# Small head pairs spread over three stages of the attention, and VectorE's order from a clock that counts blocks

### Which function is being tuned?

```python
# x: (8, 4096, 1024)
xn = _layernorm(x)
kqv = xn @ W_kqv.T                       # 16 heads of 64 features
score = einsum('bhsd,bhnd->bhsn', q, k) / sqrt(1024) + slope[h] * (n - s)
s = softmax(score) @ v                   # slope[h] = 2 ** (-(h + 1) / 2)
out = xn                                 # three cycles of a coupling network
for _ in range(3):
    tf = sigmoid(gelu(gelu(gelu(out@w1+b1)@w2+b2)@w3+b3)@w4+b4)
    out = out + (0.1 + 0.2 * (0.7 * gf + 0.3 * tf - 0.5) * 2) * twist(out)
x = x + s * silu(out)
```

### What was edited?

The order of the pairs and the stages that interleave them are new. A stage now also holds a shift for each pair: in the third stage pair 1 runs four chunks behind, and its last four chunks run in the fourth stage. The list of VectorE is made from cumulative blocks (plus 0.25 for each group) instead of 8 for each round of two groups, with other costs for the entries. Buffers are placed anew for the new order, and two waits are renumbered. The jobs, their groups and every instruction of a job are as before.

```diff
-PAIRS = [5, 7, 6, 3, 4, 2, 1, 0]
-STAGES = [(0,), (1,), (2, 3), (4, 5, 6, 7)]
-BEFORE = {4: 0, 6: 1, 7: 1}
+PAIRS = [5, 7, 2, 6, 3, 1, 4, 0]
+STAGES = [((0, 0),), ((1, 0), (2, 0)), ((3, 0), (4, 0), (5, 4)), ((6, 0), (5, -12), (7, 0))]
+BEFORE = {6: 0, 5: 1, 7: 1}
...
-            for c, i in [(c, i) for c in range(NQ) for i in stage]:
+            for c, i in [(n - d, i) for n in range(NQ) for i, d in stage if 0 <= n - d < NQ]:
...
+        through = [0.0]
+        for _, _, blocks in self.groups:
+            through.append(through[-1] + len(blocks) + 0.25)
...
-            for k, op in enumerate(self.pe[len(self.pe) - len(scores) - len(products) - len(work):]):
+            for op in self.pe[len(self.pe) - len(scores) - len(products) - len(work):]:
                 if op[0] == "AV" and self.last[self.groups[op[1]][:2]] == op[1]:
-                    urgent.append((8 * r + k, ("O", self.jno[self.groups[op[1]][:2]])))
+                    urgent.append((through[op[1] + 1], 2, ("O", self.jno[self.groups[op[1]][:2]])))
                 if op[0] == "W" and op[2] == 3:
-                    urgent.append((8 * r + k, ("W", op[1])))
+                    urgent.append((through[max(min(2 * r - 2, n), 0)], 3, ("W", op[1])))
...
-        free, made, taken = 0, 0, 0
-        for when, op in urgent:
+        free, made, taken = 0.0, 0, 0
+        for when, cost, op in urgent:
             while made < taken and (when - free >= 8 or op == ("O", made + NACC)):
                 self.dve.append(("N", made))
                 made += 1
-                free += 8
+                free += 9
             self.dve.append(op)
-            free = max(free, when) + 3
+            free = max(free, when) + cost
             taken += op[0] == "O"
...
-        weight_columns(2)
-        weight_columns(3)
+        for i in (2, 3, 4):
+            weight_columns(i)
...
-            if i > 3:
+            if i > 4:
                 weight_columns(i)
...
-            if first_unit.get(r) in (3, 5):
+            if first_unit.get(r) in (2, 4):
```

More of the change, by code:

```diff
@@ L236, in build_program @@
     KT0 = [N0P[p] // 4 * 4 for p in PAIRS]
-    q_at = (64, 109.25, 141.5, 192.5, 64, 206.25, 109.25, 119.5)
-    k_at = (72, 117.25, 149.5, 172, 72, 94.25, 117.25, 127.5)
-    v_at = (80, 125.25, 184.25, 200.5, 80, 96.25, 118.25, 128.5)
+    q_at = (64, 109.25, 206.25, 141.5, 192.5, 109.25, 64, 119.5)
+    k_at = (72, 117.25, 94.25, 149.5, 172, 117.25, 72, 127.5)
+    v_at = (80, 125.25, 96.25, 184.25, 200.5, 118.25, 80, 128.5)
     QT = [at(f"QT{i}", [128, S], BF16, q_at[i]) for i in range(NP)]
```

### What does the profiler show before the change?

How to read it: one execution, slowest core, us unless ns; L and a number is a source line. 1 busy time by engine, 2 the same in 40 slices (tenths; PEclk the granted TensorE clock), 3 DMA queues, 4 the chain that set the end, 5 groups by cost and what they waited for, 6 DMA issues and landing times.

```text
span 1582.7 us, 49473 instructions; the slowest of 8 cores (1570.1 to 1582.7 us)
## 1 busy us (share of the span) xinstructions
PE 1382.3 (87%) x18222; PEld 946.9 (60%) x18394; DVE 788.9 (50%) x1863; ACT 1335.9 (84%) x2009; POOL 50.1 (3%) x104
## 2 busy tenths in 40 slices
PE   1787799999999976999999999999999999887775
PEld 1575688888888863556654465544456554444443
DVE  3774778878787954222222222223232233555666
ACT  1355688889898938999999999999999999877884
POOL 2331000000000000000000000000000000000000
PEclk9998999999999997999999999999999999988996
DMA  8742022231312154111111102111112211333443
GB/s 184 207 160 61 1 89 74 68 94 55 108 55 83 38 136 112 51 32 32 45 33 32 32 23 46 33 41 52 42 53 61 64 43 50 94 102 101 112 115 111
DMA packets 122391, 115.58 MB, mean 73 GB/s; under 512 B 8368, under 2 KB 106928, under 8 KB 121776
## 3 DMA queue, kind: packets, MB, share of 16 engines
q1 hardware_dynamic: 118848, 101.26, 21.4%
q0 software_dynamic: 3312, 11.14, 4.5%
HBM read 89.96 MB, written 33.55 MB: 78 GB/s over the span
## 4 chain that ended last, share of the span: by engine, by line
PE 74%; DVE 8%; issue 6%; DMA 5%; ACT 3%; DVEq 3%; POOL 0%; SPq 0%; ACTq 0%; POOLq 0%
PE PS L742 19%; PE PS L760 18%; PE PS L508 13%; PE PS L524 10%; PE PS L608 7%; DMA XT<-x 3%; PE PS L603 3%; DVE ACC L1370 2%; PE PS L536 2%; ACT PB L872 2%; DVE SST L1388 2%; DMA XF<-x 2%; DVEq L1377 1%; DVEq L1390 1%; PE PS L478 1%
## 5 line engine op out<-in xcount | busy, mean ns | idle before, releaser
L872 ACT ACTIVATE PB<-PS 128x1024 bf16<-128x1024 f32 (+2 forms) x1088 | 909.9, 1074 | 47.9 <-PE PS L742 43.2
L742 PE MATMUL PS<-QT,KT 64*128 64x256 bf16 x3888 | 378.1, 276 | 37.1 <-ACT PB L872 19.1
L760 PEld LDWEIGHTS PS<-VB,PB 128*128 128x128 bf16 x7776 | 279.7, 98 | 208.9 <-issue 208.7
L760 PE MATMUL PS<-VB,PB 128*128 128x66 bf16 x7776 | 350.8, 195 | 59.0 <-DVE ACC L1370 57.2
L742 PEld LDWEIGHTS PS<-QT,KT 64*128 64x128 bf16 x3888 | 149.3, 95 | 263.7 <-issue 236.6
L508 PE MATMUL PS<-XB,W 128*128 128x256 bf16 x1536 | 208.8, 277 | 0.0
L524 PE MATMUL PS<-H,W 128*128 128x256 bf16 x1536 | 182.1, 276 | 10.4 <-ACT H L797 9.6
L524 PEld LDWEIGHTS PS<-H,W 128*128 128x128 bf16 x1536 | 150.0, 99 | 33.0 <-issue 14.6
L1370 DVE COPY ACC<-PS 128x264 f32<-128x264 f32 x128 | 55.1, 431 | 222.8 <-PE PS L760 222.1
L508 PEld LDWEIGHTS PS<-XB,W 128*128 128x128 bf16 x1536 | 150.8, 100 | 18.9
L608 PE MATMUL PS<-XB,WQ 128*128 128x512 bf16 x398 | 131.9, 392 | 17.4 <-DVE VB L1220 9.4
(11 more groups left out here) (98 smaller groups left out, 1214.1 us busy)
## 6 DMA issues: line engine op xcount, KB each, us to landing
XT<-x SPq DMA_DIRECT2D x32, 512.0 KB, 5.5
XF<-x SPq DMA_DIRECT2D x32, 512.0 KB, 7.1
g_s<-TY SPq DMA_DIRECT2D x32, 512.0 KB, 3.9
GS<-g_s SPq DMA_DIRECT2D x128, 128.0 KB, 2.6
XS<-x SPq DMA_DIRECT2D x128, 128.0 KB, 2.7
out<-SST SPq DMA_DIRECT2D x128, 128.0 KB, 1.9
WKV<-wkv POOLq DMA_DIRECT2D x8, 512.0 KB, 6.9
W<-w POOLq DMA_DIRECT2D x1, 2048.0 KB, 19.0
```

The lines of the kernel that those rows point to most:

```text
L742: x = TE.matmul(BANK[2 * (g % 3) + b % 2][:, (b // 2) * 256:(b // 2 + 1) * 256], KT[i][hh * 64:(hh + 1) * 64, (nt - KT0[i]) * 128:(nt - KT ...
L760: x = TE.matmul(BANK[6][:, (2 * hh + j) * VW:(2 * hh + j + 1) * VW], PB[g % NPB][:, col_of(b) + j * 128:col_of(b) + (j + 1) * 128], vbv[i] ...
L872: x = SE.activation(out=dst[:, k, t], in_=src[:, k, t], func=AF.Exp, bias=-MARGIN, scale=1.0 / 32.0)
```

### What were the times without the change?

| | before |
|---|---|
| median of 3 runs | 1587.29 us |
| profiled execution: its time / span of the slowest core | 1584.19 / 1582.7 us |
| TensorE (PE) busy | 1382.3 us (87%) |
| ScalarE (ACT) busy | 1335.9 us (84%) |
| VectorE (DVE) busy | 788.9 us (50%) |
| exponentials, all sizes (L872) | 1088 instructions, 909.9 us, mean 1074 ns |
| granted TensorE clock of the slowest core | 0.964 |

### Did it help?

The kernel now needs 3.0% less time.

The changed kernel takes 1536.35 us (median of 6 runs), beside 1584.4 us for the kernel before in the same rounds: a ratio of 0.9699 (95% interval 0.9683 to 0.9715), 3.0% faster. The forecast was 1550 us, in a range of 1535 to 1569.

A forecast was written before the change was run, and what follows sets the result against it. ScalarE's exponentials bound mid-attention; in the last stage ScalarE idled 62.1 us as copies stood behind finishes. 62.1 - 8 - 14 - 3 gave 37 us less than 1587: 1550 us, range 1535 to 1569.

The forecast's parts named there:

- The main cause: Last stage: copies stand behind finishes, 2.29 us after the copy before; TensorE waits 46.2 us, ScalarE idles 62.1 us.
- only idle time is won: Moved jobs' exponentials take as long in their new stages, so the gain comes only from ScalarE's 62.1 us idle.
- fewer jobs beside the long one: Last stage: 28 of 64 jobs leave; pair 4 with one short job gives VectorE about 9 us for 4.6 us.
- sets finishes into gaps measured in blocks: VectorE's list: the change places finishes in gaps counted in blocks; named with the gain, given no size.
- The term for the tail: End of the kernel: of the tail's 21.1 us of ScalarE idle time, 14 us would be left.
- 8 us left ahead of the tail: Before 1540 us: of 41.0 us of ScalarE idle time, 8 us would be left.
- 3 us of new stalls: Earlier stages: 3 us added for new stalls at job ends.
- The feared stalls: Full earlier stages: 1.5 us at each of 28 moved jobs, 42 us, giving 1596 us; slower by over 2%: 0.03.
- a further delay: Last stage: TensorE's clock sinks to 0.81 and 0.65 in two stretches, delaying scores further; no time given.

### Why was the prediction right?

**The main cause is shown.** In the last stage of the kernel before, a chunk of queries had four jobs, three of them short. A finish is VectorE's division, gating and addition of x for a job that has ended; it takes 1.95 us, and such finishes stood ahead of the copies that free the one bank of value products. From 1350 us on TensorE waited 42.5 us for those copies, scores came late, and ScalarE idled for 62.2 us from 700 us on. The change leaves it 16.8 us. One such wait in the timeline before: the product starts only after the copy, for which it has waited 1.52 us (start, length, what, wait):

```profile
1411.60 0.43 DVE L1370 COPY ACC<-PS 128x264 f32<-128x264 f32 x1
...
1412.17 0.41 PE L760 MATMUL PS<-VB,PB 128*128 128x66 bf16 x8 [1.52 <-DVE ACC L1370]
```

Leaving four multiplications out of each finish, in the old stages and the old order, gave a kernel 2.8% faster than before, against 3.0% for the change (ratio 0.9717 against 0.9699), and brought the idle time down to 19.4 us. The Trainium skill, page "PSUM — Partial Sum Buffer", section on bank collisions, says that TensorE must not write a bank while another engine reads it. The trace fits that, since the kernel makes TensorE wait: in these lines the new job's first product starts 0.57 us after the start of a copy of 0.43 us. No run lets the two overlap.

**The step "only idle time is won" held.** The prediction said that the exponentials take as long in the stages they move to. ScalarE's idle time fell by 45.5 us of the 49.8 us between the spans; 4.3 us came from its busy time, which had not been forecast and is not explained.

**The step "fewer jobs beside the long one" held, and it is room as well as order.** Of a chunk's three short jobs the change leaves one beside the long job, so that VectorE has time between copies. A finish takes 1.95 us, and with ScalarE full the long job's copy comes 6.35 us after the short job's. With the old stages and a list that ran all four finishes (7.8 us) beside the long job, no short copy stood behind a finish, and the time was still 1.0015 of before: the long job's copy waited instead, and TensorE 2.37 us for it in the chunk shown. With only pair 1 put back into the last stage, three finishes (5.85 us) about fit beside a long job, and the order of the list then decided: 1575.9 us with finishes ahead of 23 short copies, 1550.5 us with none (two executions; ScalarE idled 29.0 us). Moving pair 1 away as well gave the remaining 14 us of the 39.6 between 1575.9 and 1536.35. The prediction gave pair 4 and one short job 9 us; in the changed kernel their long copies stand 7.4 us apart, still more than the 4.8 us that VectorE needs for two finishes and two copies.

**The half of the change that retimes the list brought nothing.** VectorE's list is made by a clock that counts blocks of keys instead of rounds. With the old count in the new stages the ratio was 0.9702 against 0.9699: both make the same list from job 44 of the 128 on. With the new count in the old stages the kernel was 0.5% slower. The prediction counted "sets finishes into gaps measured in blocks" as part of the gain, without a term of its own; that part is refuted. The new clock charges 9 blocks for a finish, and in the old stages that keeps the backlog of copies at its limit of four, where each finish is forced ahead of the next copy. The charge itself is no exaggeration: ScalarE's 1024-wide exponentials, four blocks each, end 0.92 us apart where it is full (326 in 299.7 us, from 800 to 1100 us before; each takes longer than that, since they overlap), so 1.95 us are 8.5 blocks. With a charge of 5 the same program would list 17 of the 48 short copies behind a finish, and with 3 none; those lists were not run.

**The term for the tail was mis-sized.** The forecast, 1587 - 37 = 1550 us, left ScalarE 14 of the last 21.1 us of idle time. The changed kernel has 7.4 us from 1500 us to its end. The rows show why. ScalarE's last exponentials, before and after:

```profile
1567.47 0.87 ACT L872 ACTIVATE PB<-PS 128x256 bf16<-128x256 f32 x2 [0.43 <-PE PS L760]
```

```profile
1499.89 25.83 ACT L877 ACTIVATE PB<-PS 128x1024 bf16<-128x1024 f32 x35
```

Before, the exponentials ended at 1568.3 us, 14.4 us ahead of the end of the span, since three short jobs closed the last chunk, two of their copies behind finishes, and four finishes followed the last copy. After, 35 exponentials run without a gap to 1525.7 us, 7.2 us ahead of the end, and two finishes follow the last copy. The other two terms, 8 us left ahead of the tail and 3 us of new stalls, together 11, measured 9.4: 3.2 from 1350 to 1500 us and 6.1 before that. So of the 11 us by which the gain exceeded the forecast (48 instead of 37), about 7 lie in the tail, 2 in the idle time ahead of it and 4 in ScalarE's busy time; the sum is 13 because the two profiled spans differ by 49.8 us and not by 48. The measured time lies another 3 us below the forecast because the kernel before took 1584.4 us in these rounds and not 1587.

**The feared stalls stayed small.** The way to a slower kernel was 1.5 us lost at each of the 28 moved jobs, 42 us. From 700 to 1350 us the changed kernel's ScalarE idles for 6.1 us, against 0.5 before: 5.6 us of new idle time, against the 3 us that the forecast had added and the 42 feared. The moved jobs run beside 64-block jobs, whose 16 exponentials take about 15 us at the 0.92 us above (an estimate), and a chunk there has two or three finishes.

**TensorE's clock follows the waits; its price stays open.** The forecast named it as a further delay. The granted clock was 0.81 from 1400 to 1450 us, a stretch of waits, before and is 1.00 there after. The Trainium skill, page "TensorE: Matmul & The Clock Gate", part 1, says that the clock is set by how busy TensorE has been; the trace agrees in direction. With half of the last stage's query projections left out, the granted clock from 1350 to 1500 us, as a mean over the eight cores, fell from 0.94 to 0.83 and the kernel became 0.7% slower; with half as much again it rose to 0.97 and the kernel was 0.25% slower, for some 24 us more work. How many of the 48 us the clock carries was not isolated: no run holds it fixed.

### What carries over to other kernels?

- Where jobs share one accumulator, look at whether the engine that empties it has deferred work in front of the copy. Compare the deferred work of one period with the longest job in it. Where it did not fit here (7.8 us against 6.35), an order that ran it all beside the long job only moved the wait there (ratio 1.0015), and what helped was to move jobs to another stage or to make the work lighter. Where it about fit (5.85 us), the order alone was worth 25 of the 39.6 us that keeping pair 1 in the last stage had cost.
- A busy share hides this: VectorE was about 62% busy in the stage that it held up (144.5 of the last 233 us). Look at who waits for its copies, and at what stands ahead of each copy in its list.
- A static schedule that makes deferred work wait for a gap of its full length keeps the backlog at its limit where the gaps are short, and each deferred piece is then forced in at the worst place, ahead of the next copy: 42 of 48 short copies here. Count such places in the list before running it.

### What was not expected of the hardware?

- Less work for TensorE made the kernel slower. Leaving out about half of the last stage's 512-wide products gave a ratio of 1.0073, with a granted clock of 0.64 to 0.86 in the slowest core's stretches from 1350 to 1540 us. Score products of 64x256 took 322 ns on average from 1350 us on, against 285 ns with the added work and 291 ns before, and TensorE was busy as long as before (169 and 170 us). In this stage full of waits the granted clock went down with the work between them and up with more of it; how much of the 12 us comes from that was not isolated.
- More work was nearly free: some 24 us added to the last stage cost 4 us (1.0025), and TensorE's waits for copies fell from 42.5 to 31.8 us. That fits added work that runs where TensorE would have waited, and a granted clock of 0.97 against 0.94.
